# A four-layer graph network: one-hot compares of 32 steps in one instruction in place of 16

**Profile.** One profiled execution on the slowest core, in us unless ns is written; L12 is line 12 of the kernel. 1 busy time (PEld: TensorE's weight loads), 2 busy tenths in 40 slices (PEclk: granted clock), 3 DMA queues, 4 the chain that ended last, 5 costly groups with the idle time before them and its releaser, 6 DMA issues. The chain is left out here.

```text
span 8705.7 us, 166743 instructions
## 1 busy us (share of the span) xinstructions
PE 6760.0 (78%) x47814; PEld 4801.8 (55%) x47814; DVE 5677.7 (65%) x10584; ACT 1855.6 (21%) x4749; POOL 5988.0 (69%) x5797
## 2 busy tenths in 40 slices
PE   3788867778877568888888677787787788877874
PEld 3677755555655356666666455555554455555543
DVE  9999876666666665555555566666665566666664
ACT  0577623333333200000000211111111111111110
POOL 2221277777777767777777677777777677777777
PEclk7999989999999789999999899998988888999997
DMA  5300034444444322222222322222222322222222
GB/s 192 154 16 15 25 81 115 116 116 114 116 117 115 86 60 78 78 79 79 78 78 77 102 76 75 75 76 75 73 75 78 102 75 73 75 76 74 75 72 63
DMA packets 696071, 734.83 MB, mean 84 GB/s; under 512 B 344179, under 2 KB 407027, under 8 KB 693108
## 3 DMA queue, kind: packets, MB, share of 16 engines
q1 hardware_dynamic: 396198, 327.23, 12.7%
q0 software_dynamic: 185600, 197.76, 11.2%
q10 hardware_dynamic: 114198, 208.88, 6.4%
HBM read 428.29 MB, written 305.03 MB: 84 GB/s over the span
## 5 line engine op out<-in xcount | busy, mean ns | idle before, releaser
L830 POOL DMA_INDIRECT gat<-typed_table,idx x2738 | 2796.1, 1021 | 897.3 <-issue 703.7
L830 POOL DMA_INDIRECT gat<-node_table,idx x2640 | 2668.2, 1011 | 839.8 <-issue 720.9
L1869 PE MATMUL ps<-big 128*128 128x320 bf16 x14700 | 2328.4, 312 | 133.9 <-DVE big L1342 133.5
L1869 PE MATMUL ps<-shared,big 128*128 128x320 bf16 x11760 | 1911.2, 327 | 50.2 <-DVE big L1342 50.2
L1869 PEld LDWEIGHTS ps<-big 128*128 128x128 bf16 x14700 | 1482.2, 102 | 757.7 <-DVE big L1342 112.0
L1869 PEld LDWEIGHTS ps<-shared,big 128*128 128x128 bf16 x11760 | 1254.5, 107 | 626.7 <-issue 50.5
L1933 PE MATMUL ps<-ident,gat 128*128 128x128 f32 x3136 | 649.0, 290 | 1112.5 <-DVE gat L1438 836.3
L928 ACT COPY dmp<-ps 128x256 f32<-128x256 f32 x1568 | 580.4, 370 | 3133.2 <-PE ps L1887 3124.1
L1933 PEld LDWEIGHTS ps<-ident,gat 128*128 128x128 f32 x3136 | 382.6, 145 | 1488.3 <-issue 1469.2
L1355 DVE SCALAR_TENSOR_TENSOR picked_nodes<-node_ids,nodes_in_groups,ps 128x320 f32<-128x320 f32 x882 | 478.9, 543 | 933.4 <-PE ps L1869 575.8
L1433 DVE COPY idx<-srct_i 128x4 int32 (+1 forms) x784 | 140.3, 179 | 1257.9 <-DMA gat<-typed_table,idx 1257.8
(11 more groups left out here) (314 smaller groups left out, 7211.0 us busy)
## 6 DMA issues: line engine op xcount, KB each, us to landing
scan_rows<-dmp ACTq DMA_DIRECT2D x784, 256.0 KB
flags<-keep_and_type_rows SPq DMA_DIRECT2D x784, 128.0 KB
spread_table<-tsl SPq DMA_DIRECT2D x101, 576.0 KB
shared<-spread_table SPq DMA_DIRECT2D x196, 288.0 KB
group_rows<-node_group_rows SPq DMA_DIRECT2D x392, 128.0 KB
gat<-typed_table,idx POOLq DMA_INDIRECT x2738
gat<-node_table,idx POOLq DMA_INDIRECT x2640
typed_table<-shared SPq DMA_DIRECT2D x20, 1280.0 KB, 4.5
```

Source lines behind the costliest of these rows:

```text
L830: nc.gpsimd.indirect_dma_start(gat[:, k, g // ST, g % ST, :], None, table[:, :], bass.IndirectOffsetOnAxis(ap=idx[:, k, g:g + 1], axis=0)) ...
L1869: last = nc.tensor.matmul(product_bank(q, n), by[:, half(q, n), a, :], rows[:, t, a, :, :].rearrange("p d b -> p (d b)"), start=a == 0 and ...
```

**Old kernel.**

| | before |
|---|---|
| median of 3 runs | 8674.9 us |
| lowest to highest | 8671.98 to 8681.43 us |
| profiled execution, its own time | 8707.55 us |
| its span | 8705.7 us |
| PE busy | 6760.0 us (78%), 47814 instructions |
| DVE busy | 5677.7 us (65%), 10584 instructions |
| ACT busy | 1855.6 us (21%) |
| POOL busy | 5988.0 us (69%) |

**Task.**

```python
h = relu(layernorm(x))
norm = rsqrt(out_deg[src] * in_deg[dst])
agg = segment_sum(h[src] * norm[:, None], dst, num_segments=N)   # first layer: this
x = x + gelu(agg @ w1 + b1) @ w2 + b2
...   # layers 2 to 4: edge MLP with max, weighted mean, two typed convolutions
```

**Modification.** Two steps are compared by one set of three instructions, so each instruction has twice the elements. The one-hot tiles are two pairs of double size where four pairs of single size were. `s_soh` counts two steps at once, when both are made. `scan_block` goes ahead of the compares of steps 2 and 3, `mask_sources` behind those of steps 0 and 1. Tiles of later layers (`flags`, `grows`, `picked`) move into the memory of one of the doubled tiles.

```diff
+        late = sb("flags_group_rows_and_picks", [P, HB * CW])
+        cut_f, cut_g = KD * SH, KD * SH + K * P // 2
+        flags = late[:, 0:cut_f].bitcast(bf16).rearrange("p (r k n) -> p r k n", r=2, k=KD)
+        grows = late[:, cut_f:cut_g].bitcast(f16).rearrange("p (k e) -> p k e", k=K)
+        picked = late[:, cut_g:cut_g + D * JB].rearrange("p (d b) -> p d b", d=D)
...
+        def doubled(a, w):
+            return a.bitcast(f16).rearrange("p (q w i) -> p q w i", q=2 * HB // HQ, w=w)
+
+        oh2 = [oh[:, :, :, :, :].rearrange("p b q w i -> p (b q) w i"),
+               doubled(ws[:, :, :].rearrange("p j d -> p (j d)")[:, 0:HB * P], P)]
+        ol2 = [ol[:, :, :, :, :].rearrange("p b q w i -> p (b q) w i"), doubled(late[:, :], CW)]
...
+                n, w, q = vals.shape[0], ids.shape[1], vals.shape[1] // HQ
+                return v.tensor_tensor(to, ids.unsqueeze(1).to_broadcast([n, q, w, HQ]),
+                                       vals.rearrange("p (q i) -> p q i", i=HQ).unsqueeze(2).to_broadcast([n, q, w, HQ]),
                                        ALU.is_equal)
...
             def group_of_steps(g, live, more):
-                for n in range(8):
-                    h, b = n // 4, n % AHEAD
+                for n in range(0, 8, 2):
+                    h, b = n // 4, n // 2 % 2
                     if n % 4 == 0:
                         dve.wait_ge(s_key, 2 * g + h + 1)
-                    if live(1) or n >= AHEAD:
-                        dve.wait_ge(s_stb, 32 * g + 4 * (n + 1 - AHEAD))
-                    for to, ids, f in ((oh4[b], iota_hi[:, :, :], 0),
-                                       (ol4[b][:, :, 0:J * WN, :], iota_r[:, 0:J * WN, :], 1),
-                                       (ol4[b][:, :, J * WN:CW, :], iota_r[:, J * WN:CW, :], 2)):
-                        last = onehots(to, ids, keys[:, f, n * HB:n * HB + HB])
-                    last.then_inc(s_soh, 1)
-                    if n == 1 and more(1):
-                        mask_sources(g + 1)
                     if n % 4 == 2 and live(1):
                         scan_block(2 * g + h - 2, h, is_at(g, 1) and h == 0, live(2))
-                    if n % 4 == 3 and (live(1) or h):
+                    if live(1) or n >= 4:
+                        dve.wait_ge(s_stb, 32 * g + 4 * n - 8)
+                    for to, ids, f in ((oh2[b], iota_hi[:, :, :], 0),
+                                       (ol2[b][:, :, 0:J * WN, :], iota_r[:, 0:J * WN, :], 1),
+                                       (ol2[b][:, :, J * WN:CW, :], iota_r[:, J * WN:CW, :], 2)):
+                        last = onehots(to, ids, keys[:, f, n * HB:(n + 2) * HB])
+                    last.then_inc(s_soh, 2)
+                    if n == 0 and more(1):
+                        mask_sources(g + 1)
+                    if n % 4 == 2 and (live(1) or h):
                         sum_terms(2 * g + h - 1, 1 - h, live(2) or live(1) and h)
...
             def group_of_steps(g, live, more):
                 for n in range(8):
-                    h, b = n // 4, n % AHEAD
+                    h, b, q = n // 4, n // 2 % 2, n % 2 * HB // HQ
                     pe.wait_ge(s_soh, 8 * g + n + 1)
                     for r in range(4):
                         if live(1) or n > 0:
                             pe.wait_ge(s_acc, 32 * g + 4 * n + r - 3)
                         for c in range(4 * r, 4 * r + 4):
-                            last = nc.tensor.matmul(bank(r)[:, c % 4 * CW:c % 4 * CW + CW], oh4[b][:, c // HQ, :, c % HQ],
-                                                    ol4[b][:, c // HQ, :, c % HQ],
+                            last = nc.tensor.matmul(bank(r)[:, c % 4 * CW:c % 4 * CW + CW], oh2[b][:, q + c // HQ, :, c % HQ],
+                                                    ol2[b][:, q + c // HQ, :, c % HQ],
                                                     start=True, stop=True)
```

More of the change, by code:

```diff
@@ L70 @@
 SLOTS = TP * WN
-AHEAD = 4
 JB = 5
@@ L176, in gnn_kernel @@
         node_id = sb("node_ids", [P, JB])
-        grows = sb("group_rows", [P, K, P], f16)
-        picked = sb("picked_nodes", [P, D, JB])
         ident = sb("ident", [P, P])
@@ L208, in gnn_kernel @@
         gat = sb("gat", [P, K, GH, ST, D])
-        flags = sb("flags", [P, 2, KD, SH], bf16)
+        late = sb("flags_group_rows_and_picks", [P, HB * CW])
[3 more added lines that the diff above has]
+        picked = late[:, cut_g:cut_g + D * JB].rearrange("p (d b) -> p d b", d=D)
         keep8 = flags[:, :, :, :].rearrange("p r k n -> p (r k) n")
@@ L1130, in onehots @@
             def onehots(to, ids, vals):
-                n, w = vals.shape[0], ids.shape[1]
-                return v.tensor_tensor(to, ids.unsqueeze(1).to_broadcast([n, HB // HQ, w, HQ]),
-                                       vals.rearrange("p (q i) -> p q i", i=HQ).unsqueeze(2).to_broadcast([n, HB // HQ, w, HQ]),
+                n, w, q = vals.shape[0], ids.shape[1], vals.shape[1] // HQ
+                return v.tensor_tensor(to, ids.unsqueeze(1).to_broadcast([n, q, w, HQ]),
+                                       vals.rearrange("p (q i) -> p q i", i=HQ).unsqueeze(2).to_broadcast([n, q, w, HQ]),
                                        ALU.is_equal)
```

**Estimate beforehand.** The prediction took nearly always busy VectorE and a ring through TensorE to bind the stage. The ring's growth of 3.35 us a group over 38 groups gave 8675 + 127 = 8802 us, with 8765 to 8840 us in 8 of 10 cases.

**Outcome.** The edit cost 2.6% of the run time.

| | before | after |
|---|---|---|
| median | 8676.8 us (4 runs) | 8901.8 us (4 runs) |
| lowest to highest | 8671.98 to 8681.43 | 8896.15 to 8906.61 |
| ratio | | 1.0259, 95% interval 1.0241 to 1.0277 |
| span of the profiled execution | 8705.7 us | 8894.4 us |

What follows compares the result with a forecast made beforehand.

Steps and rivals of the forecast that it cites:

- Direction and mechanism: Block-sum stage: handing step 0 over together with step 1 lengthens the ring through TensorE; 0.92 chance of slower by over 0.2%.
- The ring's own length: VectorE-TensorE ring around the block sum: halves grow by 1.5 and 1.8 us, 3.35 us a group, 127 us over 38 groups.
- VectorE's part: Ring's stretch on VectorE between the block sum and the hand-over: grows by 2.05 us, from 2.62 to about 4.65 us.
- The clock: TensorE in this stage: more idling could lower its clock and add some tens of us, the range's upper end.
- Step 0: TensorE's part of the ring: takes 1.01 us where it took 1.57, since ScalarE has drained the banks by then.
- The saving: VectorE's fixed cost: a pair of steps takes 0.2 us less, 0.8 us a group, 30 us in all if VectorE alone limits.
- The prediction's other side: TensorE takes the doubled hand-over without VectorE waiting on the block; saved fixed cost shows alone, about 8645 us; faster: 0.04.

**Why the prediction was right in its direction and too low in its size.**

**Direction and mechanism held.** The prediction said that VectorE's block sum stands in a ring: one-hots of step 0, TensorE's step 0, first half block, step 1, second half block, then the sum, then the next one-hots. It said that handing over two steps at once puts a second step's compares into that ring. That is the main cause of the measured outcome: TensorE gets step 0 only when step 1 is made too, and VectorE in turn waits for TensorE before every block sum, 293 us in all where it was 53. The kernel before, with nothing changed but that the one-hots are handed over by pairs, takes 8913.7 us, a ratio of 1.0262 against 1.0259 for the whole change. With steps 0 and 1 compared and handed over singly again, and everything else of the change kept, the kernel took 8726.5 us, and 37 us of the 225 remain.

**The ring's own length was about right.** It was forecast to grow by 1.5 us in one half of a group and 1.8 in the other, 3.35 us a group, 127 us in all. When matmuls of no use filled TensorE's wait and kept its clock at 1.00, the stage (from the first block sum to the last) was 907.4 us long where it was 795.1 before. That is 112 us more, or 3.0 us a group, of which 1.2 us are in the one half (10.96 us from sum to sum, 9.78 before) and 1.9 in the other (13.40, 11.45 before). VectorE's part was forecast at 4.65 us from the sum to the hand-over and took 4.8 in the changed kernel.

**The clock was the term that was mis-sized.** The step that failed is the price of TensorE's lower clock: the prediction put it at nothing in its sum and into its range only, as "some tens of us". It was about 104 us, nearly half of the loss, and that put the measured 8901.8 us above the range of 8765 to 8840 us. When 11 matmuls filled each wait, the clock stayed at 1.00 and the kernel took 8807.6 us, a ratio of 1.0140 where the changed kernel has 1.0259; the stage shrank from 1011.2 to 907.4 us. Without them the granted clock of the stage was 0.86 to 0.88, where the kernel before had 1.00. It was 1.00 in the stretch before a wait of 2.15 us, 0.50 over the first 2.2 us of work after it, and 1.00 again 3.2 us after the wait ended. Of the two levels, 2.4 and 1.2 GHz, the 25 matmuls of the first half block ran in part at the lower: 2.79 and 3.48 us where 2.22 stood. Step 0 was forecast to shrink to 1.01 us and took 1.73 and 1.42; with the wait filled it took 1.01 and 1.02. The clock and the ring make 216 of the 225 us, the growth of the stage; the other 9 lie outside it or in the scatter, and aren't settled. The Trainium skill, in "TensorE: Matmul & The Clock Gate", section "Wait — 56ns, not 53.3ns?", has back-to-back matmuls start N / 2.4 GHz + 2.5 ns apart at the full clock and N / 1.2 GHz apart at half. For 25 of 192 columns that makes, as an estimate, 2.06 and 4.0 us. The trace agrees for the first (the weight loads of the second half block, at a clock of 1.00, take 2.04 us). Those of the first half block took 3.35 and 2.66 us, between the two, as a burst does that begins at the lower level and ends at the upper.

The lower clock costs so much here because nearly all of it falls into the ring. TensorE is busy for 75 to 77% of the changed kernel's stage, which looks like slack. But step 0 and the first half block are just the work that VectorE waits for, and they are the first work after the wait, which runs at the lower clock. With the wait filled, 2.85 us pass from the first matmul of step 0 to the end of the half block's weight loads. In the changed kernel it is 4.48 us in one half and 4.09 in the other (1.13 + 3.35 and 1.43 + 2.66). That is 1.6 and 1.2 us more, some 2.8 us for this one group, and the stage grew by as much: 26.97 us a group where it was 24.20 with the wait filled.

**The saving was real and won no time here.** VectorE is 30 us less busy, as forecast. The prediction's other side had the time at 8645 us if the ring had slack, so that VectorE did not wait on the block. The ring had none. And by the rows of before a saving on VectorE would have brought nothing even then, for a second ring of the same length runs beside it, through TensorE and ScalarE; that is read from the trace, and no run tests it by itself. Its timeline shows TensorE's weight loads (L1724 the first half block, L1757 the steps, L1729 the second half block) and ScalarE's casts (L984) in one half of a group of the kernel before:

```profile
607.37 2.04 PEld L1724 LDWEIGHTS ps<-big,shared 128*128 128x128 bf16 x25
...
609.39 0.93 PEld L1757 LDWEIGHTS ps<-ol,oh 128*128 128x128 f16 x16
...
610.28 2.05 PEld L1729 LDWEIGHTS ps<-big,shared 128*128 128x128 bf16 x25
...
612.57 0.86 PEld L1757 LDWEIGHTS ps<-ws 128*128 128x128 f16 x16
...
613.00 3.69 ACT L984 CAST big<-ps 128x464 bf16<-128x464 f32 x8 [1.00 <-PE ps L1757]
...
616.96 2.01 PEld L1724 LDWEIGHTS ps<-big 128*128 128x128 bf16 x25
```

From one first half block (607.37) to the next (616.96) it has next to no gap. The half block, step 1, the second half block with its eight small matmuls and step 2 follow one another. Then come the eight casts of steps 2 and 3 on ScalarE, which free the banks for the last matmuls of the next step 0, and the next half block follows those. That is 9.59 us here, and the other half, with the key copy in it, has the remaining 11.6 of the group's 21.20 us. By this chain a group would still take about 21.2 us if VectorE's compares took no time, as an estimate; TensorE's steps waited only 0.3 us in 600 for VectorE's tiles in the kernel before. A busy share of 93 to 95% on VectorE did not mean that its work alone set the time; it had 1.3 us a group to spare. When the block sum was moved behind the next pair of compares, out of the first ring, with all compares doubled, the kernel took 8755.5 us, still 1.0081 of the time before. Its timeline shows why in part: the compares of steps 0 and 1 also wait for ScalarE's key copy, and TensorE waits 1.30 us for that pair in one half of each group.

The Trainium skill advises, in "VectorE: DVE Perf Modes", section "The TRN2 errata — SBUF-src ops pay a fixed extra latency per instruction", tiles of 512 elements or more, so that the fixed cost of an instruction is spread. The trace agrees that there is one: 2286 ns for 4096 elements are 152 ns less than twice 1219. What is won is less, 29.6 us of VectorE's busy time for 456 instructions saved, or 0.065 us each, and in each half of a group it is paid for with a hand-over some 2.1 us later.

**What to carry to other kernels.**

Before two batches are put into one instruction, ask who waits for the first of them: a merged instruction hands over its first result when its last is done. Where that result stands in a ring between engines, the ring grows by the whole second batch, and the instruction overhead saved is small beside it. And where a change makes TensorE wait in a ring, price the first work after each wait at the lower clock, since that is the work the others are waiting for; matmuls of no use in the gap show quickly how much of a loss is clock.

**What the runs showed of the hardware that was not expected.**

TensorE's granted clock reacted to short pauses. With idle times of 2.15 to 2.41 us once in every 12 to 15 us, and 1.57 us ahead of the key transposes, the stage ran at 0.86 to 0.88. With the same 1.57 us, but the longer ones filled but for 0.15 and 0.49 us, it ran at 1.00. The kernel before had the 1.57 us as its longest pause and ran at 1.00. The kernel with the moved sum had pauses of 1.30 and 1.57 us in one half of a group and ran at 0.95 to 0.97. There the same pause of 1.30 us was followed by a half block of 3.06 to 3.68 us in 18 groups and of 2.22 us in 20, so the length of the pause alone does not say whether the clock falls; what else decides it stays open.
